# Embedding all in fp32, text transposes between its chunks, two issuing engines for the loads, bias added late

**Profiler page.** The page is one execution under the profiler, slowest core; times in us unless marked ns, Lnnn a source line. Parts: engine busy times, 40 slices in busy tenths (PEclk is TensorE's granted clock), DMA queues, the critical chain, the costliest instruction groups (busy, mean ns, idle before and its releaser), DMA issues.

```text
span 146.4 us, 2271 instructions
## 1 busy us (share of the span) xinstructions
PE 131.5 (90%) x842; PEld 116.8 (80%) x842; DVE 113.3 (77%) x252; ACT 66.1 (45%) x98; POOL 71.8 (49%) x80
## 2 busy tenths in 40 slices
PE   7997599779999899937999999999999399999992
PEld 7685398458888489927999888888799389999992
DVE  0089957998986977997779998899785398998721
ACT  3006339282763884643130437678684154633000
POOL 1027504941969097999520211000199899995000
PEclk9999869999999999999999999999999999999999
DMA  4999950000000000000000057888400021102222
GB/s 132 319 411 387 403 215 4 0 0 2 0 0 0 0 4 0 0 0 0 4 0 0 0 20 26 29 27 33 18 4 0 2 72 36 40 0 72 72 76 72
DMA packets 4875, 9.08 MB, mean 62 GB/s; under 512 B 640, under 2 KB 3200, under 8 KB 4608
## 3 DMA queue, kind: packets, MB, share of 16 engines
q1 hardware_dynamic: 4864, 8.93, 26.4%
HBM read 6.83 MB, written 1.57 MB: 57 GB/s over the span
## 4 chain that ended last, share of the span: by engine, by line
PE 31%; DVE 24%; DMA 17%; POOL 15%; issue 7%; SPq 3%; ACT 0%; POOLq 0%; DVEq 0%
PE psum L423 20%; DMA spread_parts<-row_parts 12%; DVE bn_stats L957 5%; DMA h<-text_in 5%; PE psum L489 4%; PE psum L429 4%; POOL h L835 3%; DVE bn_slope L973 2%; DVE act_qkv L1131 2%; POOL embed_lo L875 2%; SPq L405 2%; POOL bn_rstd L816 2%; DVE xn L938 2%; DVE up_sign L1125 2%; POOL norm_rstd L811 2%
## 5 line engine op out<-in xcount | busy, mean ns | idle before, releaser
L423 PE MATMUL psum<-down_sign,gT_hi 128*128 128x256 f32 x96 | 23.6, 286 | 0.0
L423 PE MATMUL psum<-down_sign,gT_lo 128*128 128x256 f32 x96 | 23.3, 282 | 0.0
L811 POOL TENSOR_TENSOR norm_rstd<-norm_var,minus_half 128x4 f32<-128x4 f32 x6 | 6.7, 1116 | 31.1 <-DVE norm_var L932 31.1
L724 ACT ACTIVATE gT_hi<-psum,columns 128x512 fp32r<-128x512 f32 x24 | 15.2, 689 | 10.5 <-PE psum L429 10.5
L518 PE MATMUL psum<-up_sign,x2T_hi 128*128 128x512 f32 x48 | 19.4, 405 | 0.0
L519 PE MATMUL psum<-up_sign,x2T_low 128*128 128x512 f32 x48 | 18.8, 392 | 0.0
L1031 DVE SCALAR_TENSOR_TENSOR gT_lo<-psum,columns,gT_hi 128x512 fp32r<-128x512 f32 x24 | 16.8, 742 | 2.4 <-ACT gT_hi L724 2.4
L423 PEld LDWEIGHTS psum<-down_sign,gT_lo 128*128 128x128 f32 x96 | 18.4, 191 | 0.1
L423 PEld LDWEIGHTS psum<-down_sign,gT_hi 128*128 128x128 f32 x96 | 18.3, 191 | 0.1
L691 ACT ACTIVATE act_qkv<-psum,bn_shift,bn_slope 128x512 f32<-128x512 f32 x18 | 12.7, 777 | 12.1 <-DVE bn_shift L978 12.1
L719 ACT ACTIVATE g<-psum 128x1024 f32<-128x1024 f32 x12 | 12.3, 1027 | 9.6 <-PE psum L519 8.2
(11 more groups left out here) (99 smaller groups left out, 303.5 us busy)
## 6 DMA issues: line engine op xcount, KB each, us to landing
embed<-embed_in SPq DMA_DIRECT2D x6, 384.0 KB, 7.0
out<-h SPq DMA_DIRECT2D x12, 128.0 KB, 1.7
h<-text_in SPq DMA_DIRECT2D x2, 512.0 KB, 6.6
w_up<-w_up_in SPq DMA_DIRECT2D x1, 1024.0 KB, 10.3
w_down<-w_down_in SPq DMA_DIRECT2D x1, 1024.0 KB, 12.3
w_qkv<-w_qkv_in SPq DMA_DIRECT2D x1, 512.0 KB, 8.8
spread_parts<-row_parts SPq DMA_DIRECT2D x4, 128.0 KB, 13.7
w_qkv<-w_qkv_in SPq DMA_DIRECT2D x1, 256.0 KB, 8.2
```

The source lines that it names most:

```text
L423: last = pe.matmul(dst, stationary, moving, start=(i == 0), stop=(i == len(pairs) - 1))
L724: act.activation(gT_hi[s % 2][:, c, :], full(("gT", c, order[s])), ACT.Copy, scale=ln_w[:, c:c + 1])\
```

**Old kernel.**

| what | value |
|---|---|
| median of 2 runs | 149.66 us (148.25 and 151.07) |
| profiled execution | 148.22 us, its span 146.4 us |
| TensorE matmul busy | 131.5 us, 90% of the span |
| VectorE busy | 113.3 us, 77% |
| GpSimd busy | 71.8 us, 49% |
| ScalarE busy | 66.1 us, 45% |
| mean granted TensorE clock | 0.988 |

**Computes.**

```python
patches = ...                       # (8, 64, 768) from x
h = concat([patches @ W_tok, txt], axis=1)                # 8 x 192 tokens x 256
xn = layernorm(h)
def branch(W, g, b):                # batch norm over all tokens of the batch
    y = xn @ W.T
    return sigmoid(4 * ((y - mean(y)) * rsqrt(var(y) + 1e-5) * g + b - 1))
q, k, v = branch(Wq, ...), branch(Wk, ...), branch(Wv, ...)
vv = einsum('bhnd,bhne->bhde', heads(v), heads(v))        # 16 heads of 16
h = h + (heads(q * k) * scale @ vv) @ Wp.T + bp
u = gelu(layernorm(h) @ ternary(W_fc).T)    # ternary: sign, by the mean of |W|
h = h + layernorm(u, ln_w, ln_b) @ ternary(W_proj).T
```

**Patch.** All six chunks of the embedding are fp32 products; the split parts and their work on ScalarE and GpSimd are gone. The transposes of the two text groups stand after chunks 2 and 3. All loads were issued by SyncE; now ScalarE issues the identity, V's weights and the constants, and SyncE the rest, with the text earlier, and the patches and the text are laid out in the device's memory so that each load reads one gap-free block. The V products of text come in another order, and two K products stand ahead of V's image products. GpSimd adds the bias after the image is normalised, its second and third group behind the inverse roots of V's second half and of K's first. The converting of K's and Q's weights moves in ScalarE's and VectorE's lists.

```diff
@@ -67,15 +66,15 @@
             use(("xnT", k, group), 4 + 2 * n + k)
 
     use(("qkv", V, 0, first), 4)
-    use(("qkv", V, 0, second), 5)
-    use(("qkv", V, 1, first), 6)
+    use(("qkv", V, 1, first), 5)
+    use(("qkv", V, 0, second), 6)
+    use(("qkv", V, 1, second), 7)
     for k in range(DIM_CHUNKS):
         use(("xnT", k, image), k)
-    use(("qkv", V, 1, second), 7)
+    use(("qkv", K, 0, first), 2)
+    use(("qkv", K, 0, second), 3)
     for c in range(DIM_CHUNKS):
         use(("qkv", V, c, image), c)
-    use(("qkv", K, 0, first), 2)
-    use(("qkv", K, 0, second), 3)
     use(("qkv", K, 0, image), 4)
     use(("absmean",), 5)
     use_groups("qkv", (K, 1), (0, 6, 7))
...
@@ -375,26 +371,19 @@
         @blk.sync
         def _(sp):
             def load_embed(f):
-                sp.dma_start(embed[:, f, :], embed_in[:, f, :]).then_inc(embed_loaded[f], 16)
+                sp.dma_start(embed[:, f, :], embed_in[f]).then_inc(embed_loaded[f], 16)
 
             def load_text(n):
-                tiles = slice(GROUP_TILES * n, GROUP_TILES * (n + 1))
-                sp.dma_start(h[:, GROUP_TILES * (n + 1):GROUP_TILES * (n + 2), :], text_in[:, tiles, :])\
+                sp.dma_start(h[:, GROUP_TILES * (n + 1):GROUP_TILES * (n + 2), :], text_in[n])\
                     .then_inc(text_loaded[n], 16)
 
             load_embed(0)
+            load_text(0)
             load_embed(1)
-            load_text(0)
-            load_embed(2)
             load_text(1)
-            load_embed(3)
-            load_embed(4)
-            sp.dma_start(squares[:, :], squares_in).then_inc(identity_loaded, 16)
-            load_embed(5)
-            sp.dma_start(w_qkv[:, :, 0:DIM], w_qkv_in[:, :, 0:DIM]).then_inc(w_v_loaded, 16)
+            for f in range(2, PATCH_CHUNKS):
+                load_embed(f)
             sp.dma_start(w_qkv[:, :, DIM:3 * DIM], w_qkv_in[:, :, DIM:3 * DIM]).then_inc(w_kq_loaded, 16)
-            sp.dma_start(columns[:, :], columns_in).then_inc(constants_loaded, 16)
-            sp.dma_start(proj_bias[:, :], proj_bias_in.partition_broadcast(P)).then_inc(constants_loaded, 16)
             sp.dma_start(w_up[:, :], w_up_in).then_inc(w_up_loaded, 16)
             sp.dma_start(w_down[:, :], w_down_in).then_inc(w_down_loaded, 16)
             sp.dma_start(w_proj[:, :, :], w_proj_in).then_inc(w_proj_loaded, 16)
@@ -541,44 +530,41 @@
                 pe.matmul(psum[:, 7, 0:P], ones[:, :], ones[:, :], start=True, stop=True)
 
 
-            for f in range(PATCH_CHUNKS):
-                if f == PATCH_CHUNKS - 2:
-                    pe.wait_ge(identity_loaded, 16)
-                    for n in range(2):
-                        for k in range(DIM_CHUNKS):
-                            transpose_xn("xnT", k, order[n])
-                if f in EMBED_SPLIT:
-                    part = EMBED_SPLIT.index(f)
-                    pe.wait_ge(embed_lo_ready, part + 1)
-                    hi, lo = embed_hi[:, part, :], embed_lo[:, part, :]
-                    operands = [(hi, hi), (hi, lo), (lo, hi)]
-                else:
-                    pe.wait_ge(embed_loaded[f], 16)
-                    operands = [(embed[:, f, :], embed[:, f, :])]
+            def embed_chunk(f):
+                pe.wait_ge(embed_loaded[f], 16)
                 for t in range(IMAGE_TILES):
-                    for n, (patches, weights) in enumerate(operands):
-                        last = pe.matmul(psum[:, BANK[("embed", t)], 0:DIM], patches[:, P * t:P * (t + 1)],
-                                         weights[:, GROUP:GROUP + DIM], start=(f == 0 and n == 0),
-                                         stop=(f == PATCH_CHUNKS - 1 and n == len(operands) - 1))
+                    last = pe.matmul(psum[:, BANK[("embed", t)], 0:DIM], embed[:, f, P * t:P * (t + 1)],
+                                     embed[:, f, GROUP:GROUP + DIM], start=(f == 0), stop=(f == PATCH_CHUNKS - 1))
                     if f == PATCH_CHUNKS - 1:
                         last.then_inc(bank_full[BANK[("embed", t)]], 1)
 
+            def xnT_group(group):
+                for k in range(DIM_CHUNKS):
+                    transpose_xn("xnT", k, group)
+
             first, second, image = order
+            embed_chunk(0)
+            embed_chunk(1)
+            embed_chunk(2)
+            pe.wait_ge(identity_loaded, 16)
+            xnT_group(first)
+            embed_chunk(3)
+            xnT_group(second)
+            embed_chunk(4)
+            embed_chunk(5)
             pe.wait_ge(w_qkv_lo_ready, 1)
             pe.wait_ge(xT_lo_ready, 2)
             qkv(V, 0, first)
+            qkv(V, 1, first)
             pe.wait_ge(xT_lo_ready, 4)
             qkv(V, 0, second)
-            qkv(V, 1, first)
-
-            for k in range(DIM_CHUNKS):
-                transpose_xn("xnT", k, image)
             qkv(V, 1, second)
-            qkv(V, 0, image, lows_ready=DIM_CHUNKS * 2)
-            qkv(V, 1, image)
+            xnT_group(image)
             pe.wait_ge(w_qkv_lo_ready, 2)
             qkv(K, 0, first)
             qkv(K, 0, second)
+            qkv(V, 0, image, lows_ready=DIM_CHUNKS * 2)
+            qkv(V, 1, image)
             qkv(K, 0, image)
 
             bank = claim(("absmean",))
@@ -725,26 +711,21 @@
                         .then_inc(gT_hi_ready, 1)
 
             first, second, image = order
+            act.dma_start(squares[:, :], squares_in).then_inc(identity_loaded, 16)
             act.preload_act_table(ACT.Sigmoid)
-
-            def split_embed(part):
-                act.wait_ge(embed_loaded[EMBED_SPLIT[part]], 16)
-                act.activation(embed_hi[:, part, :], embed[:, EMBED_SPLIT[part], :], ACT.Copy)\
-                    .then_inc(embed_hi_ready, 1)
-
-            for part in range(len(EMBED_SPLIT)):
-                split_embed(part)
-            for k in range(DIM_CHUNKS):
-                xT_hi("xnT", xnT_hi, k, first)
+            act.dma_start(w_qkv[:, :, 0:DIM], w_qkv_in[:, :, 0:DIM]).then_inc(w_v_loaded, 16)
+            act.dma_start(columns[:, :], columns_in).then_inc(constants_loaded, 16)
+            act.dma_start(proj_bias[:, :], proj_bias_in.partition_broadcast(P)).then_inc(constants_loaded, 16)
             act.wait_ge(w_v_loaded, 16)
             w_hi(V)
-            for k in range(DIM_CHUNKS):
-                xT_hi("xnT", xnT_hi, k, second)
+            for group in (first, second):
+                for k in range(DIM_CHUNKS):
+                    xT_hi("xnT", xnT_hi, k, group)
+            act.wait_ge(w_kq_loaded, 16)
+            w_hi(K)
             for t in range(IMAGE_TILES):
                 bank = full(("embed", t))
                 act.activation(h[:, t, :], bank[:, 0:DIM], ACT.Copy).then_inc(embed_ready, 1)
-            act.wait_ge(w_kq_loaded, 16)
-            w_hi(K)
             w_hi(Q)
             act.wait_ge(constants_loaded, 32)
             act.activation(row_weights[:, :, 0:2], hidden_affine, ACT.Copy).then_inc(row_weight_hi_ready, 1)
@@ -870,18 +851,15 @@
 
             norm_rsqrt(0, 1, 1)
             norm_rsqrt(0, 2, 2)
-            for part, f in enumerate(EMBED_SPLIT):
-                pool.wait_ge(embed_hi_ready, part + 1)
-                pool.tensor_tensor(embed_lo[:, part, :], embed[:, f, :], embed_hi[:, part, :].bitcast(fp32),
-                                   ALU.subtract).then_inc(embed_lo_ready, 1)
             norm_rsqrt(0, 3, 0)
             pool.wait_ge(constants_loaded, 32)
+            pool.wait_ge(xn_ready, TILES)
             add_bias(0, 1)
-            add_bias(1, 2)
             bn_rsqrt(0)
             bn_rsqrt(1)
+            add_bias(1, 2)
+            bn_rsqrt(2)
             add_bias(2, 0)
-            bn_rsqrt(2)
             pool.wait_ge(threshold_ready, 2)
             threshold_down(0)
             bn_rsqrt(3)
@@ -1058,41 +1036,39 @@
             norm_statistics(0, 1, second)
             normalise(0, 0, first)
             normalise(0, 1, second)
-            for k in range(DIM_CHUNKS):
-                xT_lo("xnT", xnT_hi, xnT_lo, k, k, first)
             w_lo(V)
-            for k in range(DIM_CHUNKS):
-                xT_lo("xnT", xnT_hi, xnT_lo, DIM_CHUNKS + k, k, second)
-
-            norm_statistics(0, 2, image, embedded=True)
-            w_lo(K)
-            normalise(0, 2, image)
-
+            for n, group in enumerate((first, second)):
+                for k in range(DIM_CHUNKS):
+                    xT_lo("xnT", xnT_hi, xnT_lo, DIM_CHUNKS * n + k, k, group)
             dve.wait_ge(constants_loaded, 32)
             dve.tensor_scalar(bn_gain[:, :], gain4, SIGMOID_SLOPE, None, ALU.mult).then_inc(bn_constants, 1)
             dve.tensor_scalar(bn_minus_gain[:, :], gain4, -SIGMOID_SLOPE, None, ALU.mult).then_inc(bn_constants, 1)
             dve.tensor_scalar(bn_offset[:, :], shift, V_THRESHOLD, SIGMOID_SLOPE, ALU.subtract, ALU.mult)\
                 .then_inc(bn_constants, 1)
+            w_lo(K)
+
+            norm_statistics(0, 2, image, embedded=True)
```

(28 more changed lines are left out.)

**Forecast.** Loads and embedding bound it until 22 us, then nearly always busy TensorE, limited by batch norms. Start 3.5 us, with the middle 6.3, less two 2 us waits: about 3 off 149.66, 146.5 us, range 143.7 to 149.8.

**Effect.** New time over old: 1.0166, so slower.

The changed kernel is slower: ratio to the kernel before 1.0166, 95% interval 1.009 to 1.0242; medians 151.64 us (11 executions) and 150.37 us (10). Over all executions the medians are 0.8% apart. The profiled execution took 151.64 us with a span of 149.8 us; that of before 148.22 and 146.4 us. The two kernels also differ in TensorE's warm-up at the start, which the printed diff leaves out: seven rounds of products instead of six (14 matmuls, 3.20 us, against 12 in 2.93 us).

What follows compares the result with a forecast made beforehand.

Steps and rivals of the forecast that it cites:

- The start: Loads and embedding: text comes earlier, so the first V product starts near 19 us instead of 22.34, 3.5 us gained.
- The normalisations: Eight text normalisations, 5.67 us beside GpSimd's embed_lo subtractions before: at some 0.41 us each they end near 13 us.
- the embedding's third chunk: Embedding: from about 11.2 us TensorE has three fp32 chunks (1.8 us each) and sixteen transposes (2.2 us), ending near 19.
- The new waits: TensorE at K image and absmean products: both hang on V's batch norm chain, two new waits of 2 us each.
- The wait ahead of V's image products: Before 31.64 us: V products, transposes and two K products cover the image normalisation, so waits of some 2.8 us go.
- the price of these waits: At the K products: two waits charged 2 us each; K's last products end near 40.2 us instead of 42.9.
- my adding up: Start to K: 3.5 us, with the middle 6.3, less two 2 us waits; K ends near 40.2, sum about 3 off.
- the way to the other side: Between embedding chunks: TensorE starves, clock falls to 1.2 GHz, late bias delays roots, 150.5 us; slower by over 2%: 0.07.
- Kept to the end: After K: nothing later changes, so the gain of about 3 us stays to the end.
- GpSimd: K's batch norm: two late bias groups (3 us each) hold back thresholds; it comes at about 43.2 us, before 45.93.
- the 3 us that I had forecast: Whole kernel: about 3 us off 149.66, giving 146.5 us; faster by over 2% 0.48, within 2% 0.45.

**Why the prediction was wrong.**

**The main cause.** The change puts two K products ahead of V's image products. V's batch norm, and with it the sigmoids that free the PSUM banks, then ends too late: TensorE waits 1.99 us before K's image product and 1.98 us before the absmean product. For the second wait VectorE's list is part of the cause: it has the statistics of K's image product ahead of the last step of V's second half, whose inverse root had been ready for 3.2 us, and the absmean product's bank now holds a product of that half. No run moved that step alone. That idleness is followed by half clock, from about 34.6 to 44.9 us (granted clock 0.50; the kernel before has 1.00 there), which makes four products (24 matmuls, 18 of them in it) some 4 us longer. With the same order and the waits filled by repeated products the median fell from 151.6 to 148.6 us and the mean clock rose from 0.960 to 0.986. With V's image products put back first, in TensorE's and VectorE's lists, it fell to 148.4 us. Each taken against executions of the kernel before that were measured in turns with it, the changed kernel was 1.2 to 1.3 us slower and these two 1.2 and 1.3 us faster. The order alone, put into the kernel before, made it slower by 2.3% (1.3 to 3.3%), or 1.3% by the medians of all executions.

**The start: right in kind, too large.** I forecast the first V product at 19 us instead of 22.3, because text comes earlier and its normalisations lose their competitor on GpSimd. It came at 20.1, and of these 2.2 us some 1.6 are the clock: the profiled execution of before had 0.66 from 16 to 20 us, and with its start unaltered but full clock there (the kernel before with the new order alone) the first V product came at 20.7. In three profiles with the new start and full clock it came at 19.7 to 20.1. So the start, forecast at 3.5 us, gained 0.6 to 1.0 us at full clock. The normalisations took 2.83 us instead of 5.67 and ended at 13.6 us, where I had 13. The term that was mis-sized is the embedding's third chunk: I had TensorE begin the text transposes at 11.2 us, but chunks two and three kept it waiting 1.22 and 2.01 us and the transposes began at 13.4. The work behind them took 6.8 us instead of the 7.8 forecast, which made up for part of it. The text had moved ahead of the chunks, and so had the 0.53 MB that ScalarE now issues, which SyncE had issued behind the fifth chunk or later: a chunk's median time from issue to landing rose from 7.0 to 9.0 us. The second issuing engine brought no bandwidth: from 4 to 20 us the loads moved 380 GB/s on average against 377 before, and from 8 to 12 us, just ahead of the long wait, 283 against 408. What lowered it there was not tried apart. By the Trainium skill, page "DMA: Bandwidth & Descriptors", section "Issuing engines are not separate DMA queues", loads issued by several engines run on the same 16 DMA engines and save only the issue time; the trace agrees, with 403 GB/s and a DMA share of 1.05 from 4 to 8 us while both queues ran, and 408 GB/s and 1.03 from 8 to 12 us in the kernel before, with one.

**The new waits: right in size, the second only in part by its cause.** I summed two waits of 2 us each, and that is what the profile shows, 1.99 and 1.98. I had both hang on the batch norm behind V's image products. That is so for the first. The second counts from the end of K's image product, through VectorE's list: the inverse root was there at 34.4 us and ScalarE free at 35.6, but the sigmoids began at 38.1. By an estimate from these times, with VectorE's step ahead of the K statistics the second wait would have been under 1 us at full clock; that its size came out as forecast is luck. The wait ahead of V's image products went too.

**The step that failed: the price of these waits.** I charged them with their own length and ended K's products at 40.2 us. They ended at 46.1: 1.3 us from the start (2.2 us gained instead of 3.5), 0.4 from my adding up (3.5 and 2.8 less 4 leave 2.3 us, which ends K at 40.6 and takes the sum to 147.4, not 146.5), and 4 us because TensorE came back at 1.2 GHz. A matmul that had started every 0.23 us then started every 0.43 (40.36, 40.79, 41.22 us). With the two waits filled by repeated products it stayed at 1.00 there, and K's end, counted from the start of K's image product, came 3.3 us earlier (8.54 us instead of 11.85). I had named the clock as the way to the other side, but put it between the embedding chunks, where the profile of before showed 0.66 behind a wait of 1.5 us; the same stretch should have priced the waits that I added myself. In the profiled execution the clock from 12 to 20 us was 1.00, but the danger was real: of six profiles with the new start, three had 0.57 to 0.70 from 12 to 16 us, behind a wait of 2.0 to 3.0 us for the third chunk. The Trainium skill, page "TensorE: Matmul & The Clock Gate", section "HAM oscillation — how this bites in real kernels", describes a kernel whose waits for loads between bursts of matmuls make every next burst start at the low clock. The profiles here agree in kind, with 0.50 behind two shorter waits for sigmoids, but not for every burst: behind a wait of 2.20 us the kernel before with the new order kept 1.00.

**Kept to the end: wrong both ways.** I said that a shift at K would stay. Of 3.3 us behind at K, 1.8 were left at the value products, since the kernel before had lost time on a wait of its own in the Q products (0.93 us idle, for ScalarE); a further half-clock stretch at 68 to 73 us then made it 3.5. And with V's image products first, a lead of 3.5 us at K's end became 1.4 to 1.9 us at equal clock.

**GpSimd: no part in it.** I had K's second inverse root come at 43.2 us, held back by the late bias and the thresholds. It came at 47.6, released by its own variance. With the bias back at its early place the kernel took the same time at equal clock, 149.9 us against 149.8.

**The size as a whole.** Fitted over 42 executions, 0.01 of mean granted clock is worth 1.2 us in the kernel before. The changed kernel has 0.0156 less clock, which is 1.9 us; the means differ by 1.6 us (151.8 and 150.2). At equal clock the two agree within 0.3 us. So the measured loss is clock. At equal clock the start and the shorter wait for the image normalisation paid for the new waits: without these waits the kernel is 1.4 to 1.9 us faster than the one before, with them 0.3. Against the 3 us that I had forecast, 2.7 are missing at equal clock, which is about what the start fell short (0.6 to 1.0 instead of 3.5 us), and 1.9 are the clock. The lower clock is measured; that it comes from the waits at K rests on the profiles and on the run with the waits filled. The wait for the third chunk lowers it too in some executions, also in that run's profile (0.58 from 12 to 16 us). What stays open is where each later stretch of half clock comes from: around the gram waits, at 62 to 73 us, some executions have it and the profiled one of before does not. That was not tried apart.

**What to carry to other kernels.**

A new wait of TensorE costs more than its length when the matmuls behind it run at the low clock: here 4 us of waits brought 4 us more in the profiled execution. Before moving products of a later operand ahead of the last product of an earlier one, look at what frees the PSUM banks; a reduction over all groups frees none until its last group is in. Look also at what the vector engine's list has between an inverse root and the step that uses it: a product's statistics there make the banks wait for that product. And look at the granted clock of the profile that a forecast starts from: a stretch at half clock in it looks like time that a change can win. When executions scatter by several per cent, list their mean granted clocks and compare kernels at equal clock and by their usual clock, for a change can act on either.

**What the runs showed of the hardware.**

- Two idle stretches of 2.0 us, with one product between them, were followed by or lay within half clock in all four profiles that had both (the changed kernel twice, with the early bias twice). It lasted from about 3.4 us (34 to 38 us, mean 0.57) to over 10 us. With waits of 2.20 and 0.82 us the one profile showed full clock, and one of 18 executions of the changed kernel had a mean clock of 1.0.
- One wait of 1.6 to 3.0 us for a load near 11 us was followed by a clock of 0.57 to 0.70 from 12 to 16 us in three of six profiles (waits of 2.00, 2.00 and 3.00 us) and by full clock in the other three (1.57, 1.87 and 2.01 us).
- TensorE work whose result is thrown away shortened the kernel: sixteen repeated matmuls in the waits, median 151.6 to 148.6 us (against the kernel before in the same turns, 1.2 to 1.3 us slower without them and 1.2 us faster with them).
- The mean granted clock of one unaltered kernel ranged from 0.955 to 1.0 between executions, and its time with it from 146.7 to 153.7 us.
- VectorE's operations took longer beside GpSimd's: eight normalisations 128x256 took 5.67 us beside GpSimd's subtractions and 2.83 us without them.
